# Six 1000-row embedding fields looked up by TensorE matmuls instead of gathered

### What is the reference?

```python
e = stack([tbl_f[ids[:, f]] for f in range(32)], axis=1)      # (512, 32, 16); tables of 125000, 12500, 1250 or 1000 rows
xk = e
for W in (W0, W1, W2):                                        # (32, 32, 64), (32, 64, 64), (32, 64, 64)
    xk = relu(einsum('bmd,bhd,mhk->bkd', e, xk, W))
    outs.append(sum(xk, axis=2))
h = concatenate([*outs, dense_ctx], axis=1)                   # (512, 208)
h = relu(h @ W_top1 + b_top1); h = relu(h @ W_top2 + b_top2); y = h @ W_top3
```

### What was edited?

The six fields with tables of 1000 rows are put last in the order of fields. For the seven full units (448 samples) they are no longer gathered: their tables lie in SBUF as 125 runs of 8 rows, a comparison on VectorE makes a one-hot matrix of the run, a matmul fetches the run, a second comparison keeps the row within the run, and a second matmul folds it into place. The results of all six fields are stored to DRAM once. A full unit then has 13 gathers for 16; the first two units still gather all fields. GpSimd makes 4 layer-2 chunks in small units and 5 in all full ones. The loads of layer-2 and perceptron weights are issued behind the loads of unit 0, the gathers are spread anew, and the transposes of unit 3 move to layer 2 of unit 1.

```diff
...
-FJ_MAX = M // 2
-FJS = tuple(M * n // P for n in UNITS)
+LOOKED = (8, 9, 10, 19, 20, 23)
+FIELDS = tuple(f for f in range(M) if f not in LOOKED) + LOOKED
+LOOK = len(LOOKED)
+LOOK_ROWS = 1000
+RUN = P // D
+LOOK_P = LOOK_ROWS // RUN
+UPPER = (M // 2 - LOOK) // 2
+FJ_MAX = M // 4 + UPPER
+FJS = tuple(M * n // P if n < 64 else FJ_MAX for n in UNITS)
+LATE = sum(UNITS[SMALL:])
...
+        spare = [x0sh_own[q][:, (NC - LC) * TILE:] for q in range(2)]
+        late_sb = spare[0][:, 0:LOOK * LATE].bitcast(I32)
+        lo_sb = spare[0][:, LOOK * LATE:2 * LOOK * LATE].bitcast(I32)
+        tab_sb = spare[0][0:LOOK_P, 2 * LOOK * LATE:2 * LOOK * LATE + LOOK * P]
+        hot = [spare[1][0:LOOK_P, LATE * n:LATE * n + LATE] for n in range(3)]
+        picked_sb = [spare[1][:, LATE * (3 + n):LATE * (4 + n)] for n in range(2)]
+        look_sb = spare[1][:, 5 * LATE:5 * LATE + (2 * LOOK - 1) * D + 2]
+        first_row_sb = look_sb[:, (2 * LOOK - 1) * D:(2 * LOOK - 1) * D + 1]
+        place_sb = look_sb[:, (2 * LOOK - 1) * D + 1:(2 * LOOK - 1) * D + 2]
...
+        run_ps = [x1_ps[:, 0:LATE], x1_ps[:, TILE:TILE + LATE], x2_ps[:, 0:LATE]]
+        lo_mask_ps = aux[:, 0:1].bitcast(I32)
+        looked_ps = x2_ps[0:LOOK * D, TILE:TILE + LATE]
...
-            if p < SMALL:
-                return 8, 9
-            return (2, 3, 8, 9, 11) if p >= NU - 2 else (2, 3, 8, 9)
+            return (2, 3, 8, 9) if p < SMALL else (2, 3, 8, 9, 11)
...
+            sp.dma_start(look_sb, look).then_inc(look_in, 16)
+            for j in range(0, LOOK, 2):
+                src = bass.AP(ids_late.tensor, LATE * j, [[0, P], [1, 2 * LATE]])
+                sp.dma_start(late_sb[:, LATE * j:LATE * j + 2 * LATE], src).then_inc(late_in[j // 2], 16)
+            src = bass.AP(table.tensor, (table.shape[0] - LOOK * LOOK_ROWS) * D, [[P, LOOK_P], [LOOK_ROWS * D, LOOK], [1, P]])
+            sp.dma_start(tab_sb.rearrange("p (f r) -> p f r", r=P), src).then_inc(tab_in, 16)
             sp.dma_start(ident[:], eye).then_inc(ident_in, 16)
             sp.dma_start(w0_sb[:], w0_fwd).then_inc(w0_in, 16)
             sp.dma_start(w0_bwd_sb, w0_bwd).then_inc(w0b_in, 16)
             sp.dma_start(w1_sb[:], w1).then_inc(w1_in, 16)
+
+            wait_stored(0)
+            load_rep(0)
+            load_own(0, 0)
+            load_far(0)
+            for g in range(1, NL - 1):
+                load_own(0, g)
+            load_shared(0)
             sp.dma_start(w2_sb[:], w2).then_inc(w2_in, 16)
...
-            gather(8)
+            gather(5)
             for p in range(NU):
-                before, after = {0: ((2, 2, 2, 2), 0), 1: ((4, 4, 3, 3), 6)}.get(p, ((3, 3, 3, 3), 4))
+                before, after = ((3, 2, 2, 1) if p == 0 else (3, 3, 2, 2)), 3
...
-                whole = bass.AP(x0_dram.tensor, base, [[s, P], [8 * w, 4], [1, s]])
-                act.dma_start(whole, x0_t[:, 0:4 * s].rearrange("p (g b) -> p g b", b=s)).then_inc(x0_stored[q], 16)
-                wrap = bass.AP(x0_dram.tensor, base + M * w, [[s, P], [8 * w, 2], [1, s]])
-                act.dma_start(wrap, x0_t[:, 0:2 * s].rearrange("p (g b) -> p g b", b=s)).then_inc(x0_stored[q], 16)
+                if p < SMALL:
+                    whole = bass.AP(x0_dram.tensor, base, [[s, P], [8 * w, 4], [1, s]])
+                    act.dma_start(whole, x0_t[:, 0:4 * s].rearrange("p (g b) -> p g b", b=s)).then_inc(x0_stored[q], 16)
+                    wrap = bass.AP(x0_dram.tensor, base + M * w, [[s, P], [8 * w, 2], [1, s]])
+                    act.dma_start(wrap, x0_t[:, 0:2 * s].rearrange("p (g b) -> p g b", b=s)).then_inc(x0_stored[q], 16)
+                else:
+                    lower = x0_t[:, 0:2 * s].rearrange("p (g b) -> p g b", b=s)
+                    for row in (0, M):
+                        rows = bass.AP(x0_dram.tensor, base + row * w, [[s, P], [8 * w, 2], [1, s]])
+                        act.dma_start(rows, lower).then_inc(x0_stored[q], 16)
+                    upper = bass.AP(x0_dram.tensor, base + HALF * w, [[s, UPPER * D], [UPPER * w, 2], [1, s]])
+                    act.dma_start(upper, x0_t[0:UPPER * D, 2 * s:4 * s].rearrange("p (g b) -> p g b", b=s)).then_inc(x0_stored[q], 16)
+
+            def store_looked():
+
+                act.wait_ge(field_done, LOOK)
+                nc.scalar.activation(looked_sb[:], looked_ps, ACT.Copy).then_inc(looked_copied, 1)
+                act.wait_ge(looked_copied, 1)
+                s = UNITS[SMALL]
+                rows = bass.AP(x0_dram.tensor, SMALL * SLOT + (M - LOOK) * width(SMALL), [[s, LOOK * D], [SLOT, NU - SMALL], [1, s]])
+                act.dma_start(rows, looked_sb[:].rearrange("p (u b) -> p u b", b=s)).then_inc(looked_stored, 16)
...
+            store_looked()
...
+            def take_lo(j):
+
+                dve.wait_ge(late_in[j // 2], 16)
+                nc.vector.tensor_tensor(ids_of(lo_sb, j), ids_of(late_sb, j), lo_mask_ps.broadcast_to([P, LATE]),
+                                        ALU.bitwise_and).then_inc(lo_ready, 1)
+
+            def take_run(j):
+
+                dve.wait_ge(lo_ready, j + 2)
+                if j >= 3:
+                    dve.wait_ge(run_ready, j - 2)
+                nc.vector.scalar_tensor_tensor(hot[j % 3], ids_of(late_sb, j)[0:LOOK_P], first_row_sb[0:LOOK_P],
+                                               ids_of(lo_sb, j)[0:LOOK_P], ALU.subtract, ALU.is_equal).then_inc(hot_ready, 1)
+
+            def take_row(j):
+
+                dve.wait_ge(run_ready, j + 1)
+                if j >= 2:
+                    dve.wait_ge(field_done, j - 1)
+                nc.vector.scalar_tensor_tensor(picked_sb[j % 2], ids_of(lo_sb, j), place_sb, run_ps[j % 3],
+                                               ALU.is_equal, ALU.mult).then_inc(picked_ready, 1)
+
+            nc.vector.memset(lo_mask_ps, RUN - 1).then_inc(lo_ready, 1)
+            dve.wait_ge(lo_ready, 1)
+            for j in range(LOOK):
+                take_lo(j)
+            dve.wait_ge(look_in, 16)
+            take_run(0)
+            take_row(0)
+            dve.wait_ge(gathered[0], gathered_until(0))
+            take_run(1)
+            for j in range(2, LOOK):
+                take_run(j)
+                take_row(j - 1)
+            take_row(LOOK - 1)
...
+            def find_run(j):
+
+                pe.wait_ge(hot_ready, j + 1)
+                if j >= 3:
+                    pe.wait_ge(picked_ready, j - 2)
+                nc.tensor.matmul(run_ps[j % 3], tab_sb[:, P * j:P * j + P], hot[j % 3], start=True, stop=True).then_inc(run_ready, 1)
+
+            def find_row(j):
+
+                pe.wait_ge(picked_ready, j + 1)
+                at = D * (LOOK - 1 - j)
+                nc.tensor.matmul(looked_ps, look_sb[:, at:at + LOOK * D], picked_sb[j % 2], start=(j == 0),
+                                 stop=(j == LOOK - 1)).then_inc(field_done, 1)
+
+            pe.wait_ge(look_in, 16)
+            pe.wait_ge(tab_in, 16)
             pe.wait_ge(ident_in, 16)
+            pe.wait_ge(gath_cleared, 1)
+            find_run(0)
+            find_row(0)
             transpose_x0(0)
-            keep_busy(32, acc[1])
+            find_run(1)
+            for j in range(2, LOOK):
+                find_run(j)
+                find_row(j - 1)
+            find_row(LOOK - 1)
+            keep_busy(6, acc[1])
...
-                    if p == 2 and g == 1:
-                        transpose_x0(3)
...
-                    if p + 2 < NU and p != 1 and n == (1 if p else 5):
+                    if p + 2 < NU and n == (1 if p else 3):
...
```

More of the change, by code:

```diff
@@ L64, in mlp_stage, with build @@
     return divmod(u - 1, 2) if u else (0, 0)
-def build(nc, fold, row_base, dense_t, ids, table, w0_fwd, w0_bwd, w1, w2, w_top1, b_top1, w_top2, b_top2, w_top3, eye, y):
+def build(nc, fold, row_base, dense_t, ids, ids_late, look, table, w0_fwd, w0_bwd, w1, w2, w_top1, b_top1, w_top2, b_top2, w_top3, eye, y):
     NU = len(UNITS)
@@ L90, in build @@
         rows_sb = sb("rows_sb", [P, NJ], I32)
-        gath = [sb(f"gath{q}", [P, FJ_MAX * D]) for q in range(2)]
+        gath = [sb(f"gath{q}", [P, 2 * P]) for q in range(2)]
         ident = sb("ident", [P, P])
@@ L114, in build @@
         y_sb = sb("y_sb", [1, NB * P])
+        looked_sb = sb("looked_sb", [LOOK * D, LATE])
+        spare = [x0sh_own[q][:, (NC - LC) * TILE:] for q in range(2)]
[7 more added lines that the diff above has]
+        place_sb = look_sb[:, (2 * LOOK - 1) * D + 1:(2 * LOOK - 1) * D + 2]
         w0_bwd_sb = x2_sb[:, 0:(N0 + FG) * K].rearrange("p (c k) -> p c k", k=K)
@@ L126, in build @@
         ident_in = sem("ident_in")
+        late_in = [sem(f"late_in{n}") for n in range(LOOK // 2)]
+        look_in = sem("look_in")
+        tab_in = sem("tab_in")
+        lo_ready = sem("lo_ready")
+        hot_ready = sem("hot_ready")
+        run_ready = sem("run_ready")
+        picked_ready = sem("picked_ready")
+        field_done = sem("field_done")
```

(76 more changed lines are left out.)

### Where does the old version spend its time?

One profiled execution on the slowest core, in us unless ns is written; L12 is line 12 of the kernel. 1 busy time (PEld: TensorE's weight loads), 2 busy tenths in 40 slices (PEclk: granted clock), 3 DMA queues, 4 the chain that ended last, 5 costly groups with the idle time before them and its releaser, 6 DMA issues.

```text
span 344.0 us, 4493 instructions
## 1 busy us (share of the span) xinstructions
PE 306.9 (89%) x1766; PEld 147.6 (43%) x1766; DVE 291.4 (85%) x169; ACT 93.8 (27%) x183; POOL 234.2 (68%) x246
## 2 busy tenths in 40 slices
PE   0197689697967999999999999999999999999997
PEld 0194456263323335643334346533343364443246
DVE  2008699899959999799999999999999989996960
ACT  1001330530163011821082115510541137005112
POOL 4777775787749977498789876887795105910940
PEclk9998989898988899999999999999999999999999
DMA  6569667995695699177937991479649931400000
GB/s 209 148 196 366 178 249 234 409 394 183 195 401 239 236 403 406 49 263 277 412 140 236 410 410 37 183 258 391 263 109 416 422 131 63 183 0 2 0 0 2
DMA packets 23791, 78.27 MB, mean 228 GB/s; under 512 B 11509, under 2 KB 16121, under 8 KB 18522
## 3 DMA queue, kind: packets, MB, share of 16 engines
q1 hardware_dynamic: 12466, 75.35, 56.7%
q10 hardware_dynamic: 7208, 1.58, 2.3%
q0 software_dynamic: 4096, 1.06, 2.3%
HBM read 76.40 MB, written 1.57 MB: 227 GB/s over the span
## 4 chain that ended last, share of the span: by engine, by line
PE 41%; DMA 18%; POOL 14%; DVE 12%; issue 10%; ACT 2%; SPq 2%; ACTq 0%; DVEq 0%; POOLq 0%
PE acc L693 30%; POOL gath L359 12%; DMA x0far<-x_scratch 6%; DMA gath<-table,rows_sb 5%; DVE x0sh_own L634 5%; DMA x0sh_own<-x_scratch 4%; PE x_ps L693 3%; DVE x0sh_shared L634 3%; DMA x_scratch<-x_t 3%; DVE ring L618 3%; PE aux L815 2%; ACT x_ps L431 2%; PE aux L714 1%; POOL relu_z L368 1%; DVE x0sh_shared L629 1%
## 5 line engine op out<-in xcount | busy, mean ns | idle before, releaser
L693 PE MATMUL acc<-ring,w_sb 128*64 128x512 f32 (+1 forms) x720 | 150.2, 568 | 11.6 <-DVE ring L605 9.7
L359 POOL DMA_INDIRECT gath<-table,rows_sb x128 | 122.2, 954 | 42.8 <-issue 32.5
L618 DVE TENSOR_TENSOR ring<-x0sh_own,x_ps 128x2048 f32<-128x2048 f32 (+1 forms) x54 | 106.6, 2040 | 0.0
L693 PEld LDWEIGHTS acc<-ring,w_sb 128*64 128x64 f32 x720 | 62.6, 143 | 90.3 <-issue 64.0
L392 POOL TENSOR_TENSOR x0sh_own<-x0sh_own,x_sb 128x1024 f32<-128x1024 f32 (+1 forms) x34 | 75.4, 2253 | 35.2 <-ACT x_sb L431 35.1
L693 PE MATMUL acc<-x0sh_own,w_sb 128*64 128x512 f32 (+1 forms) x384 | 75.6, 541 | 0.3 <-DVE x0sh_own L634 0.3
L634 DVE TENSOR_TENSOR x0sh_own<-x0sh_own,x_ps 128x2048 f32<-128x2048 f32 (+1 forms) x36 | 68.1, 1952 | 0.0
L605 DVE TENSOR_TENSOR ring<-x0sh_own,aux 128x2048 f32<-128x2048 f32 (+1 forms) x18 | 36.4, 2044 | 27.3 <-DMA x0sh_own<-x_scratch 19.1
L431 ACT ACTIVATE x_ps<-acc 64x512 f32<-64x512 f32 (+1 forms) x70 | 36.9, 527 | 76.2 <-PE acc L693 58.7
L693 PEld LDWEIGHTS acc<-x0sh_own,w_sb 128*64 128x64 f32 x384 | 26.8, 137 | 42.5 <-issue 35.2
L618 DVE TENSOR_TENSOR ring<-x0sh_shared,x_ps 128x2048 f32<-128x2048 f32 (+1 forms) x18 | 36.0, 2040 | 0.0
(11 more groups left out here) (53 smaller groups left out, 127.3 us busy)
## 6 DMA issues: line engine op xcount, KB each, us to landing
x0sh_own<-x_scratch SPq DMA_DIRECT2D x14, 2048.0 KB, 14.5
x0sh_own<-x_scratch SPq DMA_DIRECT2D x18, 1024.0 KB, 8.3
x0sh_shared<-x_scratch SPq DMA_DIRECT2D x7, 2048.0 KB, 7.8
x0rep<-x_scratch SPq DMA_DIRECT2D x7, 512.0 KB
gath<-table,rows_sb POOLq DMA_INDIRECT x128
x0sh_own<-x_scratch SPq DMA_DIRECT2D x4, 512.0 KB, 5.3
x0sh_shared<-x_scratch SPq DMA_DIRECT2D x2, 1024.0 KB, 9.0
w_sb<-w SPq DMA_DIRECT2D x2, 512.0 KB, 6.4
```

Of the source, the lines that this page charges most:

```text
L359: pool.indirect_dma_start(out=gath[p % 2][:, D * jj:D * jj + D], out_offset=None, in_=table, in_offset=bass.IndirectOffsetOnAxis(ap=rows_s ...
L618: nc.vector.tensor_tensor(by_tile(ring_slot(p, turn), p), by_tile(x0_chunks(p, GC * g, GC), p), over_tiles(x1_ps, p, GC), ALU.mult).then_i ...
L693: last = nc.tensor.matmul(to[64 * t:64 * t + 64, 0:n], w, prod[:, n * t:n * t + n], start=start, stop=stop)
```

### What were the times without the change?

| what | value |
|---|---|
| median of 3 runs | 343.04 us (342.26 to 343.22) |
| the profiled execution's own time | 345.76 us |
| its span | 344.0 us |
| TensorE busy | 306.9 us (89%) |
| VectorE busy | 291.4 us (85%) |
| GpSimd busy | 234.2 us (68%), of it 122.2 us in 128 gathers |
| ScalarE busy | 93.8 us (27%) |
| HBM traffic | 227 GB/s over the span |

### Did it help?

The edit cost 2.1% of the run time.

| kernel | median | lowest to highest | ratio to before, 95% interval |
|---|---|---|---|
| before | 342.74 us (4 runs) | 342.26 to 343.22 | |
| changed | 350.72 us (4 runs) | 348.04 to 351.27 | 1.021 (1.0175 to 1.0246) |

The change made the kernel slower by 2.1% (1.75 to 2.46%). This ratio is not the one of the two medians, which is 1.023: the four runs of the changed kernel spread over 3 us. The profiled execution of before was itself 3.0 us above its median (345.76 us), so its span of 344.0 us and the 348.6 us of after differ by 4.6 us only; the 8.0 us are between the medians.

What follows compares the result with a forecast made beforehand. TensorE was taken as the limit from the third unit on, starved by late gathers before. Gains of 7.8 (waits), 2.5 (clock) and 1 (VectorE), less 2 (start), made 9.3 us: 333.7 us, 329 to 339.5 in 8 of 10.

Steps and rivals of the forecast that it cites:

- the cost of the start: Before layer 0 of the first units: lookup and moved weights cost 1 us each, 2 us off the gain.
- Lookup: Unit 0, after the first transposes: ten lookup matmuls replace 26 fillers, layer 0 begins 0 to 2.7 us later, counted 1.
- Weights: Start: the weights moved behind unit 0's loads hold up unit 1's data, counted as 1 us.
- all three waits on late gathers: TensorE before the transposes of units 3 and 4 and layer 0 of unit 3: all waits go, 7.8 us.
- 2.5 us of clock: Stretch 67 to 104 us: the granted clock returns from 0.88 to 1.00 for most of it, 2.5 of 3.8 us counted.
- The products moved to GpSimd: Two small units: VectorE is spared two small chunks in each, about 1 us gained where it paces TensorE.
- the steady units gain nothing: Steady units: the chunk taken off VectorE buys nothing, since TensorE is full.
- The other side named: VectorE is the true limit, starved time was its slack, a 4 us later start stays: 346 us; slower given 0.05.

### Why was the prediction wrong?

**The main cause.** Predicted was a gain of 9.3 us, to 333.7 us; the kernel became slower by 2.1%. The lookup and the moved weights hold up the first units by far more than the 2 us counted for them, and the products put on GpSimd take back 4.4 of the 6.4 us that its saved gathers give. Two thirds of the cost come from the start. With the layer-2 and perceptron weights loaded ahead of unit 0 again, the changed kernel fell from 1.021 to 1.0108 of before; with the lookup left out instead (a constant stored in place of its rows), to 1.0087; with both, to 0.9941; and with GpSimd's layer-2 products as before on top, to 0.9814. Going back along this line, in parts of 343 us: 13 gathers for 16, with the new spread of gathers and transposes, gain about 6.4 us; the products added to GpSimd cost 4.4 us; the moved weights 5.0 us (0.9941 to 1.0087; 3.5 us by the other order); the lookup 4.2 us (1.0087 to 1.021; 5.7 us by the other order). The sum is 7.2 us, the 2.1% that was measured; it must be, since each term is the step from one ratio to the next. The intervals of the ratios reach 0.35 to 0.9% to either side, so each term is known to 2 to 4 us. The weights' 5.0 us and the lookup's 5.7 us compare runs of one occasion, the other terms runs of two.

**The step that failed most: the cost of the start.** It was counted as 2 us, one each for the lookup and the moved weights. The trace shows TensorE 3.6 us late at layer 0 of unit 0, 6.6 us at unit 1 and 8.0 us at unit 2.
- *Lookup.* It was priced by ten matmuls of TensorE alone (10.7 us at most, where 8.0 us of filler go, matmuls that only keep TensorE busy). Two more, one field's, stand ahead of unit 0's transposes and were not counted. And the matmuls alternate with VectorE's comparisons, 0.68 us each, behind the last of which stand VectorE's sum of the layer-0 weights and its first products. These began at 28.49 us, before the change at 25.04 us:

```profile
28.49 2.35 DVE L664 TENSOR_TENSOR ring<-x0sh_own,aux 128x1024 f32<-128x1024 f32 x2
```

```profile
25.04 2.52 DVE L605 TENSOR_TENSOR ring<-x0sh_own,aux 128x1024 f32<-128x1024 f32 x2 [17.81 <-DMA x0sh_own<-x_scratch]
```

  The first lookup matmul had to wait for its loads until 13.73 us. The transposes moved from 15.82 to 18.07 us, and the fillers ended at 30.1 us. Two things delay the transposes by about as much: the first field's chain and later gathers. With the lookup's loads alone, without its comparisons and matmuls, the transposes had the gathers of unit 0 at 17.69 us (15.03 us without the loads), but the kernel took 345.85 us, hardly more than without the loads (345.04 us), and began layer 0 of unit 2 at 70.71 us, where the changed kernel began it at 73.85 us. So the cost that counts is the chain's. Loading the identity matrix earlier changed nothing that can be told from noise (349.8 us).
- *Weights.* They were put at 1 us, without a working. In the kernel before, their loads were issued in the first 9 us; the DMA share was 0.64 there and 0.55 in the next 10 us. Behind unit 0's loads they met unit 1's store, and the first load that reads this store came 8.6 us after its issue, before the change 5.7 us; in the changed kernel with the weights ahead, 4.4 us. The store is issued on ScalarE's queue and the loads on the sync engine's, yet they hold it up: from the store to its reader the DMA share is 0.96, with the weights ahead 0.82. The windows of after around the store (34 to 42.6 us) and behind it (after the length: busy us of TensorE's matmuls, its weight loads, VectorE, ScalarE, GpSimd; granted clock, DMA share, GB/s):

```profile
34.00:42.60 8.60, 7.54 (x56) 3.48 (x57) 8.55 (x8) 0.54 (x1) 6.05 (x9) 1.00 0.96 292
42.60:50.00 7.40, 1.08 (x8) 0.48 (x8) 1.26 (x2) 3.91 (x10) 2.55 (x3) 0.77 0.81 249
```

In the second stretch TensorE has 1.08 us of work in 7.4 us. The Trainium skill, "DMA: Bandwidth & Descriptors", section "Issuing engines are not separate DMA queues", says that DMAs "will ultimately run on the same 16 DMA engines and interleave with each other, regardless of the engine that started them"; the store's 8.6 and 4.4 us agree with it.

**The gain was right in kind and counted too high.** That the waits before 111 us were worth removing is right: with the lookup left out and the weights and GpSimd's products as before, the kernel ran at 0.9814 of before. But the step that all three waits on late gathers would go, 7.8 us, and 2.5 us of clock with them, failed. In the trace one went, the 2.88 us ahead of layer 0 of unit 3; the transposes of units 3 and 4 still wait 2.00 and 1.96 us for gathers. GpSimd's order was summed only by its own busy time, unit by unit. Two things were left out.

First, a gather is not done when it is issued. These are the last gather of unit 3 before the change and after it:

```profile
79.94 0.94 POOL L359 DMA_INDIRECT gath<-table,rows_sb  x1 [0.30 <-issue]
```

```profile
76.67 0.94 POOL L401 DMA_INDIRECT gath<-table,rows_sb  x1 [0.30 <-issue]
```

Its issue ends 3.3 us earlier, at 77.61 for 80.88 us, as the prediction meant it to. But the transposes that wait for it begin at 82.97 for 83.05 us: 5.4 us behind the issue for 2.2 us. The DMA share between the two was 1.01 for 0.15, so the loads of a unit are the likely cause; it is not shown, since with the start repaired a gather of unit 3 needed 5.8 us although the share had fallen to 0.19 two microseconds before the transposes began.

Second, GpSimd's sums of the layers' outputs stand in the same order, behind the products. In the trace of the changed kernel TensorE waits 2.05 us for a sum, where it did not before. With the start repaired it waited 4.13 us for it (in an execution of 343.0 us, where the median is 339.8), and with one large product fewer ahead of the sum 1.77 us. The changed kernel with only the identity loaded earlier took 349.8 us without this wait, but with 2.5 us of waits ahead of layer 0 of unit 3, so the 2.05 us by themselves do not explain the loss.

The granted clock of the stretch from 67 to 104 us stayed at 0.86 instead of returning to 1.00: it was 0.50, the lower of the two levels (1.2 GHz), from 72 to 77 us, in and behind TensorE's wait of 5.44 us (which ended at 73.85 us), and again from 85 to 87 us, behind its wait of 2.00 us.

**The products moved to GpSimd were booked as a gain of 1 us; they cost 4.4 us.** With these products back on VectorE, and the same start, the ratio went from 0.9941 to 0.9814. TensorE's wait for a sum that stands behind the products on GpSimd fell from 4.13 to 1.77 us with it. That the products also delay the gathers of unit 3 is not shown: with two small ones fewer ahead of them the last of these gathers was issued only 0.2 us earlier, since GpSimd then waited for ScalarE and for a load. Small and large products were not tried apart.

**Right was that the steady units gain nothing.** TensorE's matmuls on x0far, at the end of layer 0, in units 4 and 6, before the change:

```profile
141.98 1.09 PE L744 MATMUL acc<-x0far,w_sb 128*64 128x128 f32 x15
...
213.27 1.09 PE L744 MATMUL acc<-x0far,w_sb 128*64 128x128 f32 x15
```

and after it:

```profile
146.94 1.13 PE L846 MATMUL acc<-x0far,w_sb 128*64 128x128 f32 x15
...
218.51 1.13 PE L846 MATMUL acc<-x0far,w_sb 128*64 128x128 f32 x15
```

From the one to the other it took 71.29 us before and 71.57 us after, although VectorE makes one product fewer in each unit; and from those of unit 4 to the end both took 202 us.

**The other side named was slower by VectorE's limit, 346 us.** (Its own terms, 343 us and a start later by 4 us, give 347.) The time did end on that side, but not for that reason: VectorE had room in the steady stretch (33.18 us busy of the 37 from 141 us, 35.81 of the 37 from 178 us). The losses lie before 147 us: fixed ones at the start, and GpSimd's.

### What carries over to other kernels?

Work put into an idle beginning is free only if nothing on the chain to the first product stands behind it: price it as a chain across engines, each with its place in the order, not by the busy time of one. Transfers moved out of a quiet stretch must be laid beside the small store that the next unit waits for. Where one engine's late results (here GpSimd's gathers and sums) hold up the rest, use what is freed on it to be earlier, not for other work.

### What did the runs show of the hardware that was not expected?

- The sync engine's queue can be held up at one issue: with three broadcast loads and a table just issued, the issue of a 64 KB load took 5.27 us (before: 0.42 us), and behind unit 0's loads one of 1 KB took 4.15 us. Everything behind it in that queue waits too. In the run with the identity matrix loaded ahead, the stop fell on the 384 KB load that then came next after the table (5.09 us). The rows of after:

```profile
3.56 0.38 SPq L350 DMA_DIRECT2D x0sh_own<-table  x1
3.99 5.27 SPq L351 DMA_DIRECT2D ident<-eye  x1
9.30 0.43 SPq L352 DMA_DIRECT2D w_sb<-w_fwd  x1
```

- One short wait cost almost as much again by the clock: after TensorE's wait of 2.05 us for a sum, up to 134.88 us, 47 matmuls took 12.16 us; the same 47 took 10.46 us before, where it had not waited. The granted clock was 0.50, the lower level (1.2 GHz), from 135.5 to 138.6 us and 1.00 from 139.2 us on; before, it was 1.00 throughout these matmuls.
